# Attention's values product written in 64-row pieces, and keys copied by ScalarE before they are masked

## The diff under test

Values are multiplied per sequence and per half of the columns, so that each 64 x 128 piece lands in PSUM rows 0 to 63 or 64 to 127, the rows that `v_bd` wants. ScalarE copies the two halves from PSUM straight into `v_bd`; `v_raw`, `place_values` and its semaphores are gone. Keys are copied unmasked by ScalarE (`keys_raw`) into the SBUF tile `k_raw`, and VectorE masks from there. The values' product waits for that copy and no more for the masked keys.

```diff
--- before.py
+++ after.py
@@ -160,10 +160,10 @@
         (km0, prod_23), (act_hi, act_lo) = shared(
             "km_pad", [("km0", [P, 4, DC * BS, L], F32), ("prod_23", [P, 2, FF], F32)],
             [(n, [P, FC, BT], F32R) for n in ("act_hi", "act_lo")])
-        (q0, prob, prob_t, v_raw), (silu, act_f, x_t, x_b, result, down) = shared(
+        (q0, prob, prob_t, k_raw), (silu, act_f, x_t, x_b, result, down) = shared(
             "attn_pad",
             [("q0", [P, DC * BS, 2, L], F32)]
-            + [(n, [P, 2, 512], F32) for n in ("prob", "prob_t")] + [("v_raw", [P, 2, D], F32)],
+            + [(n, [P, 2, 512], F32) for n in ("prob", "prob_t")] + [("k_raw", [P, 512], F32)],
             [(n, [P, 2, BT], F32) for n in ("silu", "act_f")]
             + [(n, [P, 2, DC, BT], F32) for n in ("x_t", "x_b")]
             + [("result", [P, TILES, D], F32), ("down", [P, 2, BT], F32)])
@@ -235,7 +235,7 @@
 
         k_done, q_done, v_done, km_made, q_made, v_made = (
             sem("b_" + n) for n in ("k_done", "q_done", "v_done", "km_made", "q_made", "v_made"))
-        v_ld = [sem(f"b_v_ld{g}") for g in range(BLOCKS)]
+        k_raw_made = sem("b_k_raw_made")
         score_done, max_done, shift_done, exp_done, p_turned, pt_made, pv_done = (
             sem("b_" + n) for n in ("score_done", "max_done", "shift_done", "exp_done", "p_turned", "pt_made", "pv_done"))
         recip_done, on_made, proj_done = sem("b_recip_done"), sem("b_on_made"), sem("b_proj_done")
@@ -288,16 +288,6 @@
                     for j in range(4):
                         rows = adapter[:, 2 * i * PIECE:(2 * i + 2) * PIECE].rearrange("r (k j n) -> r k j n", k=2, j=4)
                         sp.dma_start(rows[:, :, j], hy_out[32 * j:32 * j + 2 * NB, i % 2]).then_inc(hy_st[i % 2], 16)
-
-                def place_values(g):
-
-                    if g == 0:
-                        sp.wait_ge(v_zero, 1)
-                    sp.wait_ge(v_made, g + 1)
-                    for p in range(2):
-                        for j in range(2):
-                            sp.dma_start(v_bd[j * L:(j + 1) * L, g * BS + p:(g + 1) * BS:2, j].rearrange("p i a b -> p i (a b)"),
-                                         v_raw[p * L:(p + 1) * L, :, j * P:(j + 1) * P]).then_inc(v_ld[g], 16)
 
                 def load_hyper(k):
                     piece = HYPER_PIECE[k]
@@ -355,14 +345,12 @@
                 load_ffn(1)
                 load_ffn(2)
                 load_hyper(7)
-                place_values(0)
                 store_chunks(2)
                 load_hyper(8)
                 load_hyper(9)
                 store_chunks(3)
                 load_hyper(10)
                 load_hyper(11)
-                place_values(1)
                 load_hyper(12)
                 store_chunks(4)
                 load_hyper(13)
@@ -605,11 +593,18 @@
                         act.activation(q_half[g][:, :, half], proj_bank(g, QUERY)[:, :].rearrange("p (a l) -> p a l", l=L),
                                        ACT.Identity, scale=mask[:, half:half + 1]).then_inc(q_made, 1)
 
+                def keys_raw(g):
+                    act.wait_ge(k_done, g + 1)
+                    wait(act, km_made, 4 * g)
+                    act.activation(k_raw[:, :], proj_bank(g, KEY)[:, :], ACT.Identity).then_inc(k_raw_made, 1)
+
                 def values_out(g):
                     act.wait_ge(v_done, g + 1)
-                    if g:
-                        act.wait_ge(v_ld[g - 1], 4 * 16)
-                    act.activation(v_raw[:, :, :].rearrange("p a b -> p (a b)"), proj_bank(g, VALUE)[:, :], ACT.Identity).then_inc(v_made, 1)
+                    act.wait_ge(v_zero, 1)
+                    for j in range(2):
+                        rows = slice(j * L, (j + 1) * L)
+                        act.activation(v_bd[rows, g * BS:(g + 1) * BS, j].rearrange("p i a b -> p i (a b)"),
+                                       proj_bank(g, VALUE)[rows, :].rearrange("p (i n) -> p i n", n=P), ACT.Identity).then_inc(v_made, 1)
 
                 def exponent(b):
                     act.wait_ge(shift_done, b + 1)
@@ -625,6 +620,7 @@
                     squares(2 * g, sq_made)
 
                 quants(2)
+                keys_raw(0)
                 quants_out(2)
                 quants(3)
                 queries_out(0)
@@ -637,6 +633,7 @@
                 act.activation(warm[:, 1:2], ones_bd[:, 0:1], ACT.Exp)
                 for b in range(NB):
                     if b == 3:
+                        keys_raw(1)
                         ffn_high(2, 1)
                         queries_out(1)
                     exponent(b)
@@ -873,9 +870,9 @@
 
                 def keys_out(g):
 
-                    dve.wait_ge(k_done, g + 1)
+                    dve.wait_ge(k_raw_made, g + 1)
                     for j in range(4):
-                        dve.tensor_scalar(km[g][:, j].rearrange("p a b -> p (a b)"), proj_bank(g, KEY)[:, :],
+                        dve.tensor_scalar(km[g][:, j].rearrange("p a b -> p (a b)"), k_raw[:, :],
                                           mask[:, 2 + j:3 + j], None, ALU.mult).then_inc(km_made, 1)
 
                 def shift(b):
@@ -1134,16 +1131,16 @@
                     if g == 0:
                         pe.wait_ge(prod_done, QUARTERS * (TILES - 1) + 2)
                     else:
-                        pe.wait_ge(v_made, 1)
+                        pe.wait_ge(v_made, 2)
                     project(g, QUERY).then_inc(q_done, 1)
 
                 def values(g):
-                    pe.wait_ge(km_made, 4 * (g + 1))
-                    for i in range(2):
+                    pe.wait_ge(k_raw_made, g + 1)
+                    for s in range(BS):
                         for c in range(DC):
-                            tok = slice(i * P, (i + 1) * P)
-                            ins = pe.matmul(proj_bank(g, VALUE)[:, i * D:(i + 1) * D], hb[g][:, c, tok], wb[:, VALUE, c],
-                                            start=(c == 0), stop=(c == DC - 1))
+                            for j in range(2):
+                                ins = pe.matmul(proj_bank(g, VALUE)[j * L:(j + 1) * L, s * P:(s + 1) * P], hb[g][:, c, s * L:(s + 1) * L],
+                                                wb[:, VALUE, c, j * P:(j + 1) * P], start=(c == 0), stop=(c == DC - 1))
                     ins.then_inc(v_done, 1)
 
                 def score(b):
@@ -1176,13 +1173,12 @@
                     pe.wait_ge(pt_made, b + 1)
                     if b == 0:
                         pe.wait_ge(bd_ones_made, 3)
-                        pe.wait_ge(v_zero, 1)
                     if s == 0:
-                        pe.wait_ge(v_ld[g], 4 * 16)
+                        pe.wait_ge(v_made, 2 * (g + 1))
                     if b % 2 == 0:
                         wait(pe, on_made, b // 2 - 1)
                     if b == 2:
-                        pe.wait_ge(v_made, BLOCKS)
+                        pe.wait_ge(v_made, 2 * BLOCKS)
                     turned = prob_t[:, b % 2].rearrange("p (c i t) -> p c i t", c=DC, i=2)
                     for half in range(2):
                         for pair in range(2):
```

## The program it belongs to

```python
# layer 1: quantised gated feed-forward        -> stage A
# layer 2: attention, then SwiGLU              -> stages B and C
q, k, v = split(h @ W_q.T), split(h @ W_k.T), split(h @ W_v.T)   # 16 heads of 16
attn = softmax(scale * einsum('bnqd,bnkd->bnqk', q, k))
o = einsum('bnqk,bnkd->bnqd', attn, v)
x = x + a_alpha * (o @ W_o.T)
# layer 3: layernorm; layer 4: adapter         -> stage D
dWd = (h_lang @ Wdd.T + bdd) * 0.1             # h_lang @ Wdd.T: "hyper", 16 chunks of 1 MB
```

## The kernel as it stood

| what | before |
|---|---|
| time, median of 3 runs | 160.16 us (159.14 to 166.92) |
| the profiled execution | 160.27 us |
| its span, slowest core | 158.5 us (cores 153.8 to 158.5) |
| mean granted clock, core 7 | 0.946 |
| TensorE busy | 135.5 us (85%) |
| VectorE / ScalarE / GpSimd busy | 93.1 / 77.5 / 53.7 us |
| chain that ended last | TensorE 55%, VectorE 15%, DMA 13%, ScalarE 7%, issue 5% |
| of it, DMA `v_bd<-v_raw` | 4% |

### One profiled run, no edit

One profiled execution on the slowest core, in us unless ns is written; L12 is line 12 of the kernel. 1 busy time (PEld: TensorE's weight loads), 2 busy tenths in 40 slices (PEclk: granted clock), 3 DMA queues, 4 the chain that ended last, 5 costly groups with the idle time before them and its releaser, 6 DMA issues.

```text
span 158.5 us, 2857 instructions; the slowest of 8 cores (153.8 to 158.5 us)
## 1 busy us (share of the span) xinstructions
PE 135.5 (85%) x1082; PEld 99.0 (62%) x1082; DVE 93.1 (59%) x177; ACT 77.5 (49%) x158; POOL 53.7 (34%) x65
## 2 busy tenths in 40 slices
PE   7859995999969995922999999869999998997862
PEld 2347854757538652412586567447999898996651
DVE  0164696998597328970096676387366488633520
ACT  3095439674554699607335452765434334333341
POOL 3045536400200005944840000203315247998300
PEclk9965999999999999595799999999999999999999
DMA  6799999954959879999679999970429500000012
GB/s 109 216 325 248 241 424 325 306 203 147 294 157 240 296 246 347 238 311 245 203 273 269 351 357 296 312 269 0 72 50 314 167 4 4 0 0 4 0 66 70
DMA packets 10159, 31.69 MB, mean 200 GB/s; under 512 B 1440, under 2 KB 5088, under 8 KB 7456
## 3 DMA queue, kind: packets, MB, share of 16 engines
q1 hardware_dynamic: 10064, 31.42, 65.0%
q10 hardware_dynamic: 80, 0.07, 0.5%
HBM read 28.34 MB, written 2.62 MB: 195 GB/s over the span
## 4 chain that ended last, share of the span: by engine, by line
PE 55%; DVE 15%; DMA 13%; ACT 7%; issue 5%; SPq 2%; POOL 1%; POOLq 0%; DVEq 0%; ACTq 0%
PE bank_h L1094 7%; PE bank_u L75 6%; PE bank_u L77 5%; PE bank_u L76 5%; DMA ring<-w_ffn 5%; DMA ring<-w_up 4%; DMA v_bd<-v_raw 4%; PE bank_u L1114 2%; PE bank_g L1114 2%; PE bank_g L1209 2%; DVE prod L746 2%; DVE prod L771 2%; PE bank_p L77 2%; PE bank_p L75 2%; PE bank_p L76 2%
## 5 line engine op out<-in xcount | busy, mean ns | idle before, releaser
L1094 PE MATMUL bank_h<-ring,small 128*32 128x512 f32 x128 | 18.7, 655 | 2.2 <-ACT hy_out L532 2.0
L404 POOL TENSOR_SCALAR mean_sq<-sumsq 128x2 f32<-128x2 f32 x6 | 1.1, 191 | 54.4 <-ACT xn L489 53.9
L457 POOL TENSOR_TENSOR act_lo<-act_f,act_hi 128x256 fp32r<-128x256 f32 x16 | 11.8, 738 | 21.4 <-ACT act_hi L680 21.4
L450 POOL TENSOR_TENSOR wc_lo<-ring,wc_hi 128x1024 fp32r<-128x1024 f32 x6 | 14.1, 2360 | 5.1 <-ACT wc_hi L540 4.9
L75 PE MATMUL bank_u<-wa_hi,a_hi 128*128 128x512 f32 x22 | 10.4, 474 | 2.7 <-ACT a_hi L500 2.7
L532 ACT ACTIVATE hy_out<-bank_h 128x512 f32<-128x512 f32 x16 | 9.5, 592 | 6.0 <-PE bank_h L1094 6.0
L680 ACT ACTIVATE act_hi<-act_f 128x256 fp32r<-128x256 f32 x16 | 6.7, 418 | 8.9 <-DVE act_f L957 8.9
L616 ACT ACTIVATE prob<-prob 128x512 f32<-128x512 f32 x8 | 5.0, 629 | 12.0 <-DVE prob L889 12.0
L75 PE MATMUL bank_u<-h_hi,wc_hi 128*128 128x256 f32 x32 | 9.3, 292 | 1.3 <-ACT h_hi L544 1.0
L76 PE MATMUL bank_u<-wa_lo,a_hi 128*128 128x512 f32 x22 | 9.6, 438 | 0.0
L77 PE MATMUL bank_u<-wa_hi,a_lo 128*128 128x512 f32 x22 | 9.6, 437 | 0.0
(11 more groups left out here) (194 smaller groups left out, 385.6 us busy)
## 6 DMA issues: line engine op xcount, KB each, us to landing
ring<-w_hyper SPq DMA_DIRECT2D x16, 1024.0 KB, 8.6
ring<-w_ffn SPq DMA_DIRECT2D x3, 1024.0 KB, 8.6
adapter_weights<-hy_out SPq DMA_DIRECT2D x32, 64.0 KB, 4.2
ring<-w_up SPq DMA_DIRECT2D x3, 512.0 KB, 9.3
ring<-w_down SPq DMA_DIRECT2D x1, 1024.0 KB, 13.6
wb<-w_attn SPq DMA_DIRECT2D x1, 1024.0 KB, 17.9
wd<-adapter_weights SPq DMA_DIRECT2D x2, 512.0 KB, 6.8
wu<-adapter_weights SPq DMA_DIRECT2D x2, 512.0 KB, 7.9
```

Source lines behind the costliest of these rows:

```text
L450: pool.tensor_tensor(wc_lo[:, i, cols], slot_of(FFN_PIECE[i])[:, cols], wc_hi[:, i, cols].bitcast(F32), ALU.subtract).then_inc(ffn_lo_made, 1)
L457: pool.tensor_tensor(act_lo[:, m], act_f[:, m % 2], act_hi[:, m].bitcast(F32), ALU.subtract).then_inc(act_lo_made, 1)
L1094: ins = pe.matmul(bank_h[32 * j:32 * (j + 1), :], cond2[:, :], slot_of(HYPER_PIECE[k])[:, j * 512:(j + 1) * 512], start=True, stop=True)
```

## Measured

The kernel now needs 0.87% less time.

| what | before | changed |
|---|---|---|
| time, median of 20 runs each | 160.56 us | 159.13 us |
| ratio to before, 95% interval | | 0.9913 (0.9892 to 0.9934) |
| span of the slowest core in the trace | 158.5 us | 156.1 us |
| spans of the eight cores | 153.8 to 158.5 us | 153.9 to 156.1 us |
| the longest wait of TensorE in the stretch, slowest core | 5.89 us, on `v_bd<-v_raw` | 4.21 us, on `ring<-w_hyper` |

The account below looks back on a forecast made before the run. Transfers were taken to bound the kernel first where the change acts, then TensorE. 160.2 us less 2 (earlier adapter product), less 0.5 (freer queue), plus 0.5 (second raw copy) gave 158.2 us, range 155.8 to 160.6 us.

Parts of the forecast that it names:

- The wait passes to the ring load: At TensorE's adapter product after the first attend: its load lands at 72.0 to 74.2 us, so only 1 to 3 us go.
- What this stretch gives back should reach the end: TensorE's timeline shows no wait from 74.16 to 98 us, so time gained in this stretch should arrive at the end.
- The masked keys should cost no more from SBUF: VectorE's masking of keys, 2.73 us from PSUM, should take no longer reading from SBUF.
- its way to the slower side: Raw copy delays rounding and split, GpSimd's split and VectorE's masking block each other, ring loads late: 163.5 us; over 2% slower 0.05.
- The lower clock would stay around the wait: TensorE's low granted clock of 0.71 around the idle time was expected to remain.
- The premise that the idle time stays above 3 us: Of TensorE's 5.89 us idle time only 1 to 3 us go, leaving above 3 us; basis for the clock staying low.
- Values in two halves cost what the whole product did: On TensorE, two halves side by side, twice the matmuls on half the rows, cost the full product's about 1.9 us.
- The freer queue, 0.5 us: Transfer queue without the values copy's eight issues of about 0.7 us: 0.5 us gained.
- The second raw copy before the last rounding, 0.5 us lost: The second raw copy stands before the last weight rounding, which feeds GpSimd's split and the loads behind: may cost 0.5 us.

Follow-up runs that it names:

- the values part alone: Changed kernel with no raw copy of keys, masked from PSUM as before; pieces and direct copies of values kept: ratio to before 0.987 (0.984 to 0.991).
- the keys part alone: Kernel before, with keys copied raw by ScalarE and masked from SBUF; values still go through the raw tile and transfers: ratio 1.017 (1.012 to 1.023).
- the kernel with the earlier product: Changed kernel with three quarters of the load of chunk 7's product sent to a spare tile that nothing reads: ratio to before 0.997 (0.994 to 1.001).

## Looking back

### Why the prediction was right, and where its steps missed

The change made the kernel 0.87% faster (ratio 0.9913, 0.9892 to 0.9934; 160.56 to 159.13 us), in the range of 155.8 to 160.6 us and 0.9 us above the 158.2 us forecast. It gained 1.4 us where 2.0 us had been forecast.

**The main cause.** TensorE no longer waits for the transfer of block 0's values (those of the first four sequences) into the block-diagonal tile `v_bd`, 5.3 to 6.4 us on six of the eight cores before (4.6 and 4.2 us on the other two, where the profile names a ScalarE copy but the last transfer landed 0.1 us before attending began). It goes on to the adapter product of chunk 7, and waits there 2.0 to 4.2 us for its 1 MB ring load. Counted from the first product of keys, that product starts 2.7 us earlier (26.7 to 24.0 us, medians of eight cores), and only 0.8 us are left at the end (110.2 to 109.4 us); the latest core gained 1.6 us (111.4 to 109.8 us), and the measured time 1.4 us. With the change to the values alone, and keys masked as before, the ratio was 0.987 (0.984 to 0.991), so the values carry the whole gain. With the same transfers put back into the changed kernel but read by nothing, the ratio was 0.996 (0.993 to 0.999): by the middle values about half of the gain is the wait, and half the freer queue; the intervals touch at 0.993, so these halves are rough.

**The wait passes to the ring load.** The prediction bounded the gain at that product by the load that was already under way: 1 to 3 us, 2 in the sum. Right as a bound; 2.7 us was measured at that product. That the time moved by nearly the 2 us of the sum is no proof of the sum, as only part of the 2.7 us arrived. With three quarters of this load sent elsewhere the product started another 2.3 us earlier, so the ring load was what was left.

**"What this stretch gives back should reach the end."** This step failed. The prediction read from TensorE's timeline that nothing was waited for between 74 and 98 us before, and took it that nothing would be. But other engines had deadlines in that stretch with little slack. Of the 2.7 us, 0.7 were left two adapter products later. Behind that, the ring loads were not freed: they wait for GpSimd's last split of weights, which ended 32.67 us after the keys before the change and 33.15 us after them with it, and the next load landed at 39.9 us in place of 39.2 us (medians).

**"The masked keys should cost no more from SBUF."** Right for block 0 (2.73 to 1.67 us), wrong for block 1, the second four sequences, where the same four instructions rose from 2.73 us to 3.9 to 5.5 us. One takes 474 ns by itself from SBUF and 741 ns from PSUM, but up to 2,579 ns, on the slowest core, beside GpSimd's weight splits of 2.4 us each. With the masks taken from PSUM again, and the raw copy kept, they took 2.73 us (2.72 us on one core). The prediction named this hold-up in its way to the slower side; it was real but did not turn the sign. It sets a time that earlier work did not get past: the adapter product of chunk 9 started 38.5 to 38.9 us after the keys on every core, and at 38.5 us again when the ring load was shortened and chunk 7's product ran 2.3 us earlier. No kernel left the splits out or moved them, so that GpSimd is what holds the masking up rests on the times of both. The Trainium skill, SBUF — State Buffer, section "Who interferes with whom", says that when VectorE is in a mode with two ports, whichever of VectorE and GpSimd issues first holds the ports they share for its whole instruction, and the other fully blocks. The trace agrees: the longest masking instruction (2,579 ns) was issued at 77.91 us, 0.14 us after a split, and ended at 80.49 us, 0.28 us after it.

**The lower clock would stay around the wait.** It did, but less: on the slowest core of each trace the granted clock was 0.79 and 0.93 in the two stretches from 68 to 80 us, against 0.71 and 0.72 before. Counted from the keys the median of the cores was 0.84 and 0.81 in the stretches from 20 to 26 and from 26 to 32 us, against 0.70 and 0.73 before. The adapter product behind the wait still took 1.93 us on the slowest core, where it takes 1.05 us at the full 2.4 GHz. The premise that the idle time stays above 3 us held on four of the eight cores (3.2 to 4.2 us; on the others 2.0 to 2.7 us).

**Values in two halves cost what the whole product did.** Right: 1.97 us against 1.95 us. The Trainium skill, TensorEngine Tiling (Array Packing), section "Key Properties", states that tiles of the array work independently; twice the matmuls in the same time agree with it.

**The freer queue, 0.5 us.** Right in size as far as the runs tell: the difference between the kernel with unread transfers and the changed one is 0.5% of 160 us, 0.8 us, with intervals that touch.

**The second raw copy before the last rounding, 0.5 us lost.** In the changed kernel the last split ended 0.5 us later than before (33.15 against 32.67 us after the keys), but in the kernel with the values part alone, which has no raw copy, it ended at 32.90 us, so about half of this is the copy's. What cost more was the masking from the copy's result. With the keys part alone the named path did act: there the last rounding ended 3.1 us later than before and the last split 3.2 us.

**A cost that the prediction left out.** The direct copy of values is two ScalarE instructions of 1.20 us together in place of one of 0.59 us. The adapter product of chunk 6, which waits for ScalarE, started 16.24 us after the keys in place of 15.79 us, and the ring load of chunk 7's product was issued at 17.35 us in place of 16.90 us (medians). The same two times stood, to 0.01 us, in every kernel with the values part.

The two parts of the change are worth very different things. The values part alone gave 0.987 (0.984 to 0.991), the keys part alone 1.017 (1.012 to 1.023): with transfers still in place, the late masking made block 1's values late too, and TensorE waited 1.3 to 3.3 us for them on five cores. The delay of rounding, split and ring loads by about 3 us stood beside it, and the two were not separated. That is close to the prediction's way to the slower side, whose 163.5 us had no sum behind it. Whether the whole change is slower than its values part isn't settled; the intervals overlap.

Why the values part, with no hold-up by masking, is not much ahead of the whole: behind that limit stands the next at nearly the same height. With the values part alone (keys masked from PSUM) and the load of chunk 7's product cut to its first quarter, chunk 9's product started at 34.5 us, 4 us ahead, and TensorE then waited up to 3.8 us for later ring loads, whose slots come free only when GpSimd has split the SwiGLU weights (the last split ended at 79.11 us, three loads were issued from 79.14 us); the ratio was 0.991. Moving those splits was not tried.

### What to carry to other kernels

When a wait is taken away, look at the next instruction's own inputs and when they land: the gain is bounded by the second-latest arrival, and after that by every deadline of the other engines in the stretch. A timeline without waits shows that the bottleneck engine is fed, not how much slack its feeders have. Before a VectorE operand is moved from PSUM to SBUF to make it faster, see what GpSimd does at that moment; the same instruction went from 741 ns to 474 ns alone and to 2,579 ns in company.

### What the runs showed of the hardware that was not expected, and one thing that was

- Four VectorE instructions beside three GpSimd ones had a fixed end. With the load of chunk 7's product shortened, masking began 27.8 us after the keys, the last split ended at 33.3 us and the masking at 34.0 us, and the work behind it started at 38.51 to 38.54 us, on all eight cores.
- A wait moved later can cost more than where it was: after 2.82 and 1.34 us of waiting the same adapter product took 1.96 us in place of 1.05 us, at the lower level of 1.2 GHz in place of 2.4 GHz. By the traces the kernel with the earlier product reached the first SwiGLU product 1.5 us later than the one with the longer wait on the ring load; by the ratios it was slower too (0.997 against 0.991), with intervals that all but touch.
- As the prediction assumed, half-width products in pairs on the two halves of TensorE's columns, 32 records of 128 columns, ran in the time of 8 records of 256 (1.97 against 1.95 us).
